# The last attention unit beside the second weight fold: splits on other engines and in another order

### What is the reference?

```python
def attn(x, w_qkv, b_qkv, w_o, b_o):
    q, k, v = jnp.split(x @ w_qkv.T + b_qkv, [1024, 1280], axis=-1)
    # 32 query heads and 8 key/value heads of 32; rope on q and k
    scores = jnp.where(causal, einsum('bhqd,bhkd->bhqk', q, k) / sqrt(32), -1e20)
    return merge(einsum('bhqk,bhkd->bhqd', softmax(scores), v)) @ w_o.T + b_o

x = x + attn(cond(x, labeler, W, lora_A, lora_B), ...)          # cond: x @ W.T + LoRA
x = x + ffn(cond2(x, language, W2, Wr, A2, B2), W_base, ...)    # both: x @ W.T + top-2 LoRAs
```

### What was edited?

Row 1's low part goes from GpSimd to VectorE, row 7's too (to VectorE behind the first softmax subtraction, with a counter of its own). ScalarE splits the three late chunks before the copy of the unit before's second values, and takes the last exponential behind the copy of the first transposed probabilities. Slice 0 runs its high passes on all four tiles before it waits for the low row. At the end the first half's probabilities are transposed ahead of slice 7, and the second tiles' slice 0 is cut in two around the second transposes.

```diff
@@ -741,6 +741,8 @@
             v, w = u - 1, u - 2
             if value:
                 probs_high(w, 0)
+                if not score:
+                    exp_scores(w, 1, False)
             if score:
                 act.wait_ge(qkv_out, v + 1)
                 act.activation(v_hl[:, 0, :, :, :, :].rearrange("p q j h d -> p (q j h d)"), qkv[:, QK:QKV], ACT.Copy).then_inc(v_high, 1)
@@ -755,6 +757,8 @@
                 if score and not main:
                     fold2.high_row(act, 2)
                     fold2.high_row(act, 3)
+                    for k in range(fold2.EARLY, KT):
+                        fold2.high_chunk(act, 0, k)
                 values_out(w, 1)
             if score:
                 act.wait_ge(qk_t, 3 * v + 1)
@@ -777,8 +781,6 @@
                 last.then_inc(vb_high, 1)
                 if not main:
                     fold2.high_row(act, 4)
-                    for k in range(fold2.EARLY, KT):
-                        fold2.high_chunk(act, 0, k)
             if nxt:
                 high_x(act, u + 1, 0)
             if score:
@@ -786,7 +788,8 @@
                     for k in range(fold2.EARLY, KT):
                         fold2.high_row(act, k)
                 exp_scores(v, 0, main)
-                exp_scores(v, 1, False)
+                if main:
+                    exp_scores(v, 1, False)
             if main:
                 act.wait_ge(low_t, u + 1)
                 act.activation(lows[:, :], low_ps, ACT.Copy).then_inc(low_high, 1)
@@ -821,8 +824,6 @@
 
         def step(u, main, score, value, nxt):
             v = u - 1
-            if score and not main:
-                fold2.low_row(pool, 1, after_other=True)
             if score:
                 pool.wait_ge(rot_re, v + 1)
                 pool.tensor_tensor(roped[:, :, :, 0], roped[:, :, :, 0], rot_t[:, 0, :, :], ALU.subtract).then_inc(rotated, 1)
@@ -836,7 +837,6 @@
                     fold2.low_chunk(pool, 0, k)
                 fold2.low_row(pool, 5, after_other=True)
                 fold2.low_row(pool, 6)
-                fold2.low_row(pool, 7)
             if score:
                 normalise(v, 0)
             if nxt:
@@ -901,6 +901,8 @@
                 if score and not main:
                     fold2.low_row(dve, 0)
                 probs_low(w, 0)
+                if score and not main:
+                    fold2.low_row(dve, 1)
             if score:
                 dve.wait_ge(qkv_out, v + 1)
                 dve.wait_ge(const_in, 16 * len(consts))
@@ -919,7 +921,7 @@
             if value:
                 probs_low(w, 1)
             if score and not main:
-                fold2.low_row(dve, 2, after_other=True)
+                fold2.low_row(dve, 2)
                 fold2.low_row(dve, 3)
             if score:
                 dve.wait_ge(qk_high, 3 * v + 1)
@@ -957,6 +959,7 @@
                     less_max(1)
                     inverse(v, 0, True)
                 else:
+                    fold2.low_row(dve, KT - 1)
                     sum_up(v, 0)
                     inverse(v, 0)
                     less_max(1)
@@ -1117,11 +1120,12 @@
 
             v = UNITS - 1
             fold2.first(pe, KT - 2)
+            transpose_p(v, 0)
             fold2.first(pe, KT - 1)
-            transpose_p(v, 0)
             attend(v, 0)
+            fold2.second(pe, 0, (4, 5))
             transpose_p(v, 1)
-            fold2.second(pe, 0)
+            fold2.second(pe, 0, (6, 7))
             attend(v, 1)
             for k in range(1, KT):
                 fold2.second(pe, k)
@@ -1224,7 +1228,7 @@
         self.t = {n: twins.plain(t[:, :]) for n, t in (("t1", room.t1), ("t2", room.t2), ("t3", room.t3), ("t4", room.t4))}
         self.gate2_raw = twins.plain(room.scratch[:, 0:KT * GATED]).rearrange("p (k c) -> p k c", k=KT)
         self.row_in = [sem(f"row_loaded{k}") for k in range(KT)]
-        self.row_high, self.row_low = sem("f2_row_high"), sem("f2_row_low")
+        self.row_high, self.row_low, self.last_row_low = sem("f2_row_high"), sem("f2_row_low"), sem("f2_last_row_low")
         self.first_in = [sem(f"f2_first_in{n}") for n in range(2)]
         self.chunk_in = [sem(f"f2_chunk_in{h}") for h in range(2)]
         self.chunk_high, self.chunk_low, self.chunk_free = sem("f2_chunk_high"), sem("f2_chunk_low"), sem("f2_chunk_free")
@@ -1268,7 +1272,7 @@
         engine.wait_ge(self.row_high, k + 1)
         if after_other:
             engine.wait_ge(self.row_low, k)
-        engine.tensor_tensor(self.room.rows[:, k, 1, :], self.raw_row(k), self.room.rows[:, k, 0, :].bitcast(F32), ALU.subtract).then_inc(self.row_low, 1)
+        engine.tensor_tensor(self.room.rows[:, k, 1, :], self.raw_row(k), self.room.rows[:, k, 0, :].bitcast(F32), ALU.subtract).then_inc(self.row_low if k < KT - 1 else self.last_row_low, 1)
 
     def part(self, s, k, m):
         return self.room.chunk[:, self.PLACE[k], m, 0:FOLD_COLS[s][0]]
@@ -1388,7 +1392,7 @@
 
     FOURTHS = 2 * HALF
 
-    def products(self, pe, n, s, i, k):
+    def products(self, pe, n, s, i, k, only=(0, 1, 2)):
 
         width = FOLD_COLS[s][0]
         cols = slice(i * P, (i + 1) * P)
@@ -1397,7 +1401,9 @@
         else:
             sh, sl = (self.room.rows[:, k, m, cols] for m in range(2))
         ch, cl = (self.part(s, k, m) for m in range(2))
-        for m, (stationary, moving) in enumerate(((sh, ch), (sh, cl), (sl, ch))):
+        passes = ((sh, ch), (sh, cl), (sl, ch))
+        for m in only:
+            stationary, moving = passes[m]
             mm = pe.matmul(self.tile(n, width), stationary, moving, start=k == 0 and m == 0, stop=k == KT - 1 and m == 2, skip_group_check=True)
         if k == KT - 1:
             at = self.diagonal(s, i)
@@ -1416,15 +1422,27 @@
     def first(self, pe, k):
 
         pe.wait_ge(self.chunk_low, k + 1)
-        pe.wait_ge(self.row_low, k + 1)
+        if k == 0:
+            pe.wait_ge(self.row_high, 1)
+        elif k < KT - 1:
+            pe.wait_ge(self.row_low, k + 1)
+        else:
+            pe.wait_ge(self.last_row_low, 1)
         if k == KT - 1:
             pe.wait_ge(self.eye_ready, 1)
-        for i in range(self.FIRST):
-            self.products(pe, i, 0, i, k)
-
-    def second(self, pe, k):
-
-        for i in range(self.FIRST, KT):
+        if k > 0:
+            for i in range(self.FIRST):
+                self.products(pe, i, 0, i, k)
+            return
+        for passes in ((0, 1), (2,)):
+            if 2 in passes:
+                pe.wait_ge(self.row_low, 1)
+            for i in range(self.FIRST):
+                self.products(pe, i, 0, i, k, passes)
+
+    def second(self, pe, k, tiles=range(4, KT)):
+
+        for i in tiles:
             if k == 0:
                 pe.wait_ge(self.out, i - self.FIRST + 1)
             self.products(pe, i, 0, i, k)
```

### What does the profiler show before the change?

One profiled execution on the slowest core, in us unless ns is written; L12 is line 12 of the kernel. 1 busy time (PEld: TensorE's weight loads), 2 busy tenths in 40 slices (PEclk: granted clock), 3 DMA queues, 4 the chain that ended last, 5 costly groups with the idle time before them and its releaser, 6 DMA issues.

```text
span 1174.0 us, 18459 instructions
## 1 busy us (share of the span) xinstructions
PE 1145.0 (98%) x6800; PEld 1027.2 (88%) x6800; DVE 686.0 (58%) x1206; ACT 409.8 (35%) x1181; POOL 206.9 (18%) x133
## 2 busy tenths in 40 slices
PE   8999999999999999999988999999999999999998
PEld 8999998888888888888878999788888788888886
DVE  5222218888788888888894334323136766666664
ACT  5212124554555544555563333111123222222221
POOL 0000114444433343333452000100000000000000
PEclk9999999999999999999999999999999999999999
DMA  7111032111111111111042214563561333322212
GB/s 255 37 37 54 9 102 72 54 46 45 45 55 52 45 45 54 45 45 36 18 165 86 61 36 144 144 200 105 162 179 51 111 108 108 108 108 93 82 60 90
DMA packets 84374, 98.34 MB, mean 84 GB/s; under 512 B 6626, under 2 KB 66914, under 8 KB 84322
## 3 DMA queue, kind: packets, MB, share of 16 engines
q1 hardware_dynamic: 84322, 97.64, 25.6%
HBM read 72.45 MB, written 25.17 MB: 83 GB/s over the span
## 4 chain that ended last, share of the span: by engine, by line
PE 92%; DVE 4%; DMA 2%; ACT 1%; issue 1%; POOL 1%; SPq 0%; DVEq 0%; POOLq 0%
PE psum L1025 23%; PE psum L1661 14%; PE psum L389 13%; PE psum L1969 12%; PE psum L1401 9%; PE psum L2030 4%; PE psum L1087 4%; PE psum L1949 4%; PE psum L1057 4%; PE psum L1072 2%; PE psum L1044 1%; PE psum L1104 1%; DVE low L895 1%; DMA raw<-x_t_scratch 1%; PE psum L2016 0%
## 5 line engine op out<-in xcount | busy, mean ns | idle before, releaser
L1025 PE MATMUL psum<-p_h,c_high_low 128*128 128x512 f32 (+1 forms) x768 | 196.4, 359 | 0.5 <-DVE qkv L981 0.5
L1025 PEld LDWEIGHTS psum<-p_h,c_high_low 128*128 128x128 f32 x768 | 133.5, 188 | 13.3 <-issue 0.7
L389 PE MATMUL psum<-c_high_low,w_h 128*128 128x256 f32 x768 | 135.3, 286 | 5.1 <-ACT w_h L499 5.1
L1661 PE MATMUL psum<-ring,rows 128*128 128x512 f32 x528 | 123.7, 392 | 1.2 <-DVE t_plain L1377 1.2
L389 PEld LDWEIGHTS psum<-c_high_low,w_h 128*128 128x128 f32 x768 | 117.3, 195 | 5.3 <-issue 5.3
L1661 PEld LDWEIGHTS psum<-ring,rows 128*128 128x128 f32 x528 | 98.8, 188 | 24.0 <-DVE t_plain L1377 2.5
L1401 PE MATMUL psum<-chunk,rows 128*128 128x384 f32 (+1 forms) x576 | 108.1, 343 | 4.8 <-DVE rows L1271 2.4
L1401 PEld LDWEIGHTS psum<-chunk,rows 128*128 128x128 f32 x576 | 102.2, 190 | 5.4 <-issue 5.4
L1025 PE MATMUL psum<-p_l,c_high_low 128*128 128x512 f32 (+1 forms) x384 | 104.3, 366 | 0.0
L389 PE MATMUL psum<-c_high_low,w_l 128*128 128x256 f32 x384 | 100.3, 286 | 0.0
L819 POOL TENSOR_TENSOR prob<-prob,sinv 128x1024 f32<-128x1024 f32 x32 | 62.0, 1937 | 125.2 <-DVE sinv L888 125.2
(11 more groups left out here) (180 smaller groups left out, 2265.1 us busy)
## 6 DMA issues: line engine op xcount, KB each, us to landing
ring_plain<-in_x_t SPq DMA_DIRECT2D x32, 256.0 KB, 2.6
attn_scratch<-ring_plain SPq DMA_DIRECT2D x16, 512.0 KB, 2.7
ring_plain<-attn_scratch SPq DMA_DIRECT2D x32, 256.0 KB, 4.1
raw<-x_t_scratch SPq DMA_DIRECT2D x16, 512.0 KB, 4.1
rest<-in_b_base SPq DMA_DIRECT2D x16, 512.0 KB, 4.2
out<-rest SPq DMA_DIRECT2D x16, 512.0 KB, 2.7
ring_plain<-in_wqkv_t SPq DMA_DIRECT2D x11, 512.0 KB, 4.4
a_raw<-in_lora_a SPq DMA_DIRECT2D x32, 128.0 KB, 2.1
```

Of the source, the lines that this page charges most:

```text
L389: mm = pe.matmul(to, stationary, moving, start=start and n == 0, stop=k == KT - 1 and n == len(passes) - 1, skip_group_check=True)
L1025: mm = pe.matmul(to, sx[:, k, :], moving(w, n, k), start=first, stop=False, skip_group_check=True)
L1661: mm = pe.matmul(self.psum[:, self.BANK_OF[i], :], w[:, cols], s, start=m == 0 and p == 0, stop=m == KT - 1 and p == 2, skip_group_check=True)
```

### What were the times without the change?

| what | value |
| --- | --- |
| time, median of 3 | 1177.81 us |
| the profiled execution's own time | 1175.81 us |
| its span in the trace | 1174.0 us |
| TensorE busy (matmul) | 1145.0 us (98%) |
| VectorE, ScalarE, GpSimd busy | 686.0, 409.8, 206.9 us |
| TensorE busy from 588.50 to 612.50 us | 20.28 us of 24.00 |
| TensorE busy from 612.50 to 634.00 us | 15.69 us of 21.50 |
| TensorE busy from 634.00 to 1174.00 us | 531.40 us of 540.00 |

### Faster or slower?

Change in run time: -0.38%.

The changed kernel takes 1171.83 us (median of 10 runs, 1170.12 to 1174.73) beside 1177.44 us for the kernel before in the same session. The ratio is 0.9962 with a 95% interval of 0.9947 to 0.9977, which is 2.7 to 6.2 us saved. The kernel is faster, by about 0.4%. Two of the ten runs of the kernel before took 5039 and 6411 us; the ratio leaves them out (the median without them is 1176.23 us), so it gives less than the 5.6 us between the two medians.

What follows compares the result with a forecast made beforehand. The prediction took the stretch to be bound by hand-overs, not by TensorE's work or one other engine alone. Its terms (+1.5, -0.5, +2.4, -2.3, +1.1, +1.9) summed to about 4.1 us saved: 1173.7 us, 8 in 10 between 1171.5 and 1176.3.

Steps and rivals of the forecast that it cites:

- Nothing behind the stretch gives the gain back: Behind the fold's first slice TensorE is busy throughout, so what is saved before should stay saved to the end.
- Slice 0 begins before its low row: +1.5: First slice: 8 of 12 matmuls, about 1.57 of 2.36 us, run before the low row is there; 1.5 us saved.
- The wait for the low probabilities grows: -0.5: Row split moved to VectorE and earlier chunk splits stand ahead of the unit's own VectorE work; 0.5 us lost.
- Row 5 without its wait: +2.4: Chunks split some 8 us sooner, so row 5 is there without TensorE's 2.36 us wait; 2.4 us saved.
- a new wait for the first half: -2.3: First transposes, now ahead of slice 7, await normalisation near 618.6 with TensorE ready near 616.4; 2.3 us lost.
- Slice 7 covers the copy: +1.1: Slice 7, now behind the first transposes, covers TensorE's 1.11 us wait for a copy; 1.1 us saved.
- the second half comes earlier: +1.9 of 2.65: Second normalisation some 4 us earlier, two fold tiles ahead of the second transposes; 1.9 of a 2.65 us wait saved.
- No gain from the clock: Clock granted at 0.92 in this stretch, worth 1.7 us; the prediction counted on no gain from it.
- The other side: Chunk splits and GpSimd beside VectorE delay scores and first normalisation 5 us more, clock falling: about 1180 us; slower given 0.07.

### Why the prediction came true, and which of its steps did not

The forecast was faster, by about 4.1 us to 1173.7 us; the kernel took 1171.83 us, and the ratio of 0.9962 is about 4.5 us. Direction, size and range held; that the size held is in part luck, since several steps of the sum did not hold and their errors fell out against each other. The sum gave 1.1 us (+1.5, -0.5, +2.4, -2.3) to what happens until the first softmax half of the last unit is ready and 3.0 us (+1.1, +1.9) to the order behind it; the runs give about 2 us to each. And about 1.4 us of the measured gain went with a higher granted clock, which the sum put at nothing (below).

The main cause is GpSimd's queue in front of one hand-over: the first softmax half of the last unit is normalised 2.9 us earlier. The stretch that counts runs from the first transposes behind the last projection to the block of 84 matmuls behind the last values. From its start to the end of that normalisation it was 33.33 us before and is 30.46 us now. From the timeline of the kernel before:

```profile
588.56 1.04 PE L1072 MATMUL psum<-ident,prob 128*128 128x128 f32 x8
...
614.53 0.26 DVE L888 RECIPROCAL sinv<-ssum 128x16 f32<-128x16 f32 x1
...
619.01 2.88 POOL L819 TENSOR_TENSOR prob<-prob,sinv 128x1024 f32<-128x1024 f32 x1
...
622.80 1.03 PE L1072 MATMUL psum<-ident,prob 128*128 128x128 f32 x8
...
634.07 15.20 PE L1401 MATMUL psum<-chunk,rows 128*128 128x392 f32 x84
```

GpSimd split three chunks and three rows one behind the other, until 619.05 us of the span, while the inverse that the normalisation needs had been there since 614.8. The change moves the chunk splits forward into a gap of GpSimd (they start 11.2 us into the stretch instead of 18.9) and the third row to VectorE. The normalisation then starts 1.9 us earlier in the stretch (28.56 against 30.45) and takes 1.90 us instead of 2.88, as VectorE's subtraction no longer runs beside it. Either move is enough. With the chunk splits alone put back the half came after 30.31 us and the kernel took 1172.38 us; with the row alone put back, 30.22 us and 1172.18 us; with both put back, 32.69 us and 1174.38 us.

In the kernel before TensorE did not stand for the half itself: its transposes came behind slice 7 at 622.80, 0.9 us after the half was ready. The same GpSimd queue held it further up, in the 2.36 us wait for row 5, and the 27 matmuls behind that wait took 6.62 us, with the clock lowered (5.19 us at full clock, in the changed kernel with the old order at the end).

The second cause is the order behind that moment. With slice 7 between the first transposes and the first values, and two of four tiles of the next slice ahead of the second transposes, the part behind the normalisation shrinks from 12.18 to 10.97 us in three traces where the clock stays full (11.37 in a fourth, with the chunk splits alone put back, since TensorE came to the half 0.5 us late). This order alone, on the kernel before, gave 1174.78 us (ratio 0.9983, 0.8 to 3.2 us saved); the change without it 1174.25 us (0.9982, 0.9 to 3.2 us). So the relief of GpSimd and the order at the end each bring roughly half of the gain.

Point by point:

- **Nothing behind the stretch gives the gain back.** Right: TensorE waits as before there, 2.7 us (2.6) at the longest, and the time fell by as much as the stretch (3.25 us in the two traces), within the interval.
- **Slice 0 begins before its low row: +1.5.** This step failed twice. TensorE then waited for the end of the bias addition, which frees the banks that slice 0 writes, so the wait fell from 1.96 to 0.73 us and not to 0.4. And none of it was seen at the end: with slice 0 in one piece again the ratio is 0.9963 instead of 0.9962, and in that trace TensorE came out of slice 0 2.5 us later while the half was ready only 0.5 us later.
- **The wait for the low probabilities grows: -0.5.** The size is right (0.93 to 1.44 us), but it is not a cost of its own. It is part of slice 0's gain handed back: TensorE waits for a VectorE queue that has work from 590 to 622 us with no listed wait.
- **Missing from the sum: VectorE beside GpSimd.** With the chunk splits in the middle of VectorE's work, two row splits took 3.42 instead of 2.59 us, the low keys 2.51 instead of 1.66, and the scores waited 0.78 us. Row 7's split, counted at 1.3 us, took 3.43.
- **Row 5 without its wait: +2.4, and a new wait for the first half: -2.3.** Both were seen (2.36 us gone, 2.00 us new), but they were added as separate terms and are one slack. With the chunk splits put back alone TensorE waited 2.35 and 0.95 us for rows 5 and 6 again, the 2.00 us vanished, and the time stayed. What counts, with the transposes ahead of slice 7, is when the half is normalised. The sum put that near 618.6 and the trace has 620.87 in a stretch that began 1.85 us later, so 0.4 us beside it.
- **Slice 7 covers the copy: +1.1, and the second half comes earlier: +1.9 of 2.65.** Right in kind. The 1.11 us wait is gone, and the second transposes have no listed wait, so the 2.65 us went whole. In the four traces in which the clock stayed full there, 0.47 or 0.48 us are lost before the two tiles and 0.15 to 0.17 us before the second transposes, which makes some 2.0 us, about what was counted.
- **No gain from the clock.** Right in the two traces: 0.92 in the same 21.5 us before and after, and 0.997 over each span. It fell elsewhere, behind the new 2.00 us wait, where the transposes took 1.93 us instead of 1.03. Over all runs this step failed: the mean granted clock was 0.9978 in ten executions of the changed kernel and 0.9957 in the 41 of the kernel before that ran beside the experiments. Among executions at 0.997 the kernel before took 1175.5 us (mean of 15) and the changed one 1172.4 us (mean of 3), 3.1 us less. So, as an estimate, about 1.4 of the 4.5 us went with the clock. Where in the kernel these executions gained it, one trace of each does not show.

The waits add up to 1.23 - 0.51 - 0.78 + 2.36 - 2.00 + 1.11 + 2.65 = 4.06 us (taking the unlisted wait as nothing), while the stretch shrank by 3.25 us in the profiled execution. The remaining 0.8 us was not separated. The lowered clock lengthens the part behind the normalisation (11.80 us here, 10.97 to 10.98 us in three executions in which the clock stayed full there), but it had lengthened the kernel before by as much or more (27 matmuls in 6.62 us instead of 5.19), so it does not explain the difference. The other side, 1180 us by a late first half, did not come: the scores were pushed back by 0.78 us and not by 5.

What the row 1 move and slice 0 do together is small: with the order at the end alone the half came at 33.65 us, with these two added at 32.69 us. The medians of those kernels, 1174.78 and 1174.38 us, don't tell them apart, and the first was profiled with the clock lowered at its slice 0. That part stays open.

### What carries over to other kernels?

When several waits of one engine lie on the way to one hand-over, don't add what each is worth: find the moment that all of them wait for, follow the queue that sets it (here GpSimd's six splits in front of one normalisation), and count that moment and what follows it. If two moves relieve the same queue, try each alone, since one may be enough. Work that needs nothing from the hand-over, like slice 7, belongs between the steps of the dependent chain rather than in front of it.

### What did the runs show of the hardware?

An elementwise operation of VectorE with both inputs in SBUF and one of GpSimd held each other up, nearly as if only one of them ran at a time. In the changed kernel GpSimd's split of row 6 ended at 616.39 us; VectorE's split of row 7, on record from 614.04, ended at 617.47, 1.08 us behind it, and one such split takes 1.22 us undisturbed. In the kernel before VectorE's subtraction, on record from 617.15, ended at 620.13, again 1.08 us behind GpSimd's last row split (619.05), and GpSimd's normalisation, on record from 619.01, took 2.88 us instead of 1.90. VectorE's maximum over the same data, which has one input (both kernels 1.22 us), was not slowed beside GpSimd. With the chunk splits moved away from VectorE's row splits those took 2.58 us again and the chunks 3.57 instead of 4.98:

```profile
599.48 2.58 DVE L1275 TENSOR_TENSOR rows<-rows_plain,rows 128x1024 fp32r<-128x1024 f32 x2
...
602.91 1.66 DVE L933 SCALAR_TENSOR_TENSOR k_l<-keys,hmask,k_h 128x256 fp32r<-128x256 f32 x4
```

That is the timeline of VectorE in the kernel with the chunk splits late; the changed kernel has 3.42 and 2.51 us in their place. The Trainium skill, "SBUF — State Buffer", section "Who interferes with whom", says that a VectorE instruction with two SBUF inputs contends with a GpSimd instruction that reads SBUF, since its second input comes through a read port that the two share. These traces agree on the contention, with the numbers above; the port itself no run here shows.

The granted clock did not follow the length of the wait. Behind the 2.00 us wait of the changed kernel it was 0.75 over six microseconds, part of them at the lower of the two levels (eight transposes in 1.93 us instead of 1.03). In the kernel with row 7 back on GpSimd, with a wait of 1.75 us, and in the one with both reliefs undone, with waits of 2.36 and 2.72 us, the windows of the same places show the full clock:

```profile
612.50:618.00 5.50, 5.13 (x30) 4.54 (x28) 4.27 (x6) 1.06 (x1) 5.50 (x3) 1.00 0.00 0
618.00:624.00 6.00, 4.62 (x34) 4.62 (x34) 4.80 (x4) 3.49 (x10) 1.33 (x1) 1.00 0.01 3
```

```profile
612.50:618.00 5.50, 3.14 (x19) 2.69 (x18) 4.27 (x6) 1.06 (x1) 5.50 (x3) 1.00 0.00 0
618.00:624.00 6.00, 3.28 (x22) 2.95 (x21) 3.00 (x1) 0.06 (x1) 4.75 (x2) 1.00 0.00 0
```

The first pair is the kernel with row 7 back, the second the one with both undone. A wait of 1.96 us before slice 0 left the clock full in the kernel before (twelve matmuls in 2.36 us), and the same wait in the changed kernel with slice 0 in one piece was followed by a fall (3.71 us). So a stretch from one trace carries the clock of that execution, worth about 0.8 us behind the normalisation (11.80 against 10.97 us), and is worth less than its digits; here the order of the kernels in the stretch and in the medians agrees, except among the four that lie within 0.7 us of each other in the median.
